# The last chunk of each group is fetched by two queues row by row into the gather buffer (two-hop graph attention, 1 core)

## The chip, the cores and the metric

One core of a Trainium2 chip runs the whole kernel. The metric is the device time of one execution in microseconds. The kernel before took 5359.61 us (median of three runs, 5353.22 to 5373.68).

## What is computed

12500 nodes have 64 features each (`x`). A graph has 212500 edges (200000 drawn ones in both directions and 12500 self loops), each with a head, a tail and one of 64 types. Two hops are made. In a hop every edge gets a logit `e = sum(([emb[head], emb[tail]] @ W) * rel[type])`, a leaky ReLU with slope 0.2, and a softmax over the edges of one head; the node's new value is the weighted sum of the tails' rows plus its own row:

```
e = leaky_relu(sum(concat(emb[head], emb[tail]) @ W * rel_e), 0.2)
alpha = exp(e - segment_max(e)[head]) / segment_sum(...)[head]
emb = segment_sum(emb[tail] * alpha, head) + emb
emb = emb / max(norm(emb), 1e-12);  res = 0.5 * res + emb
```

After the hops the output is the layer norm of `x + res`.

## The kernel before, in words

The kernel first sorts the edges by head (to about 0.77 ms of the span). After that the edges lie in 1760 chunks of 128, which form NGRP = 55 groups of CG = 32 chunks. Each hop runs over the groups; hop 0 lies at about 0.81 to 3.0 ms, hop 1 at 3.1 to 5.28 ms. Between and after them stands a short stage over all nodes.

A group's rows stand in a gather buffer `G` of two halves (`p` = 0 for even, 1 for odd groups). For each chunk, `G[:, p, u, 0:128]` is a one-hot of heads, made by VectorE (L939), and `G[:, p, u, 128:192]` are the 64 features of the chunk's 128 tails, which come from the table `tab[hop]` in memory. In step g:

- GpSimd gathers the tails of group g, one indirect DMA per chunk (L818), and waits at every eighth chunk until ScalarE has scaled the same eight chunks of group g-2 (`sc_ok`). Of the odd groups from the third on it leaves chunk 31 out. The first 24 (hop 0) or 36 (hop 1) chunks are gathered ahead of the hop's block (L119).
- TensorE makes four products per chunk for the logits (L833 to L836) and, for group g-1, the weighted sums (L882, chunks 0 to 31 within u = 12 to 27).
- VectorE waits at every eighth chunk for the gathers (`gath`), multiplies and sums each chunk's row (L954) into a logit, and in between does the softmax bookkeeping of group g-1 (L961 to L978) and adds its sums into `acc` (L995, from u = 14 on).
- ScalarE waits for `dec` (made at u = 6), takes exponentials (L897, L901) and scales the 32 chunks of group g-1 by the weights (L909, L910). Then it is idle till the next step.
- SyncE fetches the small things of a step: types `tb` in two halves, `fp`, `mt`, `lk`, `fd`. It also fetches the 128 rows of the odd groups' chunk 31 one by one: `tails` holds their byte offsets, `reg_load` brings eight of them into registers (L753), and eight DMAs of 256 bytes (L756) write the rows into a tile `own`. This is spread over two steps by `PART`: rows 0 to 23 and 24 to 71 in the even step before, rows 72 to 95 and 96 to 127 in the odd step itself; the 24 stand ahead of the second half of the types, the 48 and 32 behind the wait for `acc_ok` (L794) at the end. ScalarE copies `own` into `G[:, 1, 31, 128:192]` at the end of its odd step (L913, `own_ok`), and VectorE waits for that copy at u = 24.

Steps 0, 1 and 2 are written out; a hardware loop (`Fori`, L726) makes the steps 2i+1 and 2i+2 in one turn (a double step), 26 times in each hop; step 55 is written out behind it. Every engine has its own copy of this loop. In each engine's queue the work runs in the order in which it is written. The list of offsets is made ahead of the hops: VectorE shifts every 64th column of the index table into `spans` (L543), and SyncE writes it to `tails_d` with 4-byte pieces (L262), ahead of `links` and `first_ix` (L264, L265). A hop's block begins when all engines have ended the block before it.

Of the kernel before, what the change touches and what calls it, by code (L numbers as in the profile page):

```python
# [6 lines left out]
def gnn_kernel(nc, x, src, dst, etype, rel, W, out):  # L7
# [3 lines left out]
    L = 128  # L11
# [34 lines left out]
    tails_d = nc.dram_tensor("tails_d", [(COLS // (2 * CG)) * L], i32, kind="Internal").ap()  # L46
# [3 lines left out]
    with ctx:  # L50
# [72 lines left out]
        with ExitStack() as s0:  # L123
# [24 lines left out]
            spans = sb(s0, "spans", [L, COLS // (2 * CG)], i32)  # L148
# [202 lines left out]
            def _(dve):  # L351
# [191 lines left out]
                nc.vector.tensor_scalar(spans[:, :], ix[:, 2 * CG - 1:COLS:2 * CG], (4 * D).bit_length() - 1, None, ALU.logical_shift_left)  # L543
# [117 lines left out]
        sp_turns = sem("sp_turns")  # L661
        own_in = [sem(f"own_in{k}") for k in range(HOPS)]
        own_list, own_ok = sem("own_list"), sem("own_ok")
# [5 lines left out]
        assert NGRP % 2  # L669
        NG = 7  # L670
# [14 lines left out]
        for hop in range(HOPS):  # L685
# [4 lines left out]
            with ExitStack() as s2:  # L690
# [7 lines left out]
                own = sb(s2, f"own{hop}", [L, D])  # L698
                tails = sb(s2, f"tails{hop}", [1, L], i32)
# [43 lines left out]
                PART = [(0, 24), (24, 72), (72, 96), (96, L)]  # L743

                @block.sync
                def _(sp):
                    def fetch_list(k):
                        sp.dma_start(tails[:, :], tails_d[bass.ds(k * L, L)].rearrange("(a l) -> a l", a=1)).then_inc(own_list, 16)

                    def fetch(k, r0, r1):  # L750
                        for r in range(r0, r1, 8):
                            regs = [sp.alloc_register(f"tail{next(serial)}") for _ in range(8)]
                            sp.reg_load(regs, tails[0:1, r:r + 8])  # L753
                            for j, reg in enumerate(regs):
                                at = sp.snap(reg, donate=True, min_val=0, max_val=4 * D * N)
                                sp.dma_start(own[r + j:r + j + 1, :].bitcast(u8), flat[bass.ds(at, 4 * D)].rearrange("(a d) -> a d", a=1)).then_inc(own_in[hop], 16)  # L756
                    flat = tab[hop].rearrange("n d -> (n d)").bitcast(u8)
                    fetch_list(1)
# [3 lines left out]
                    def step(g, p, k, logits, sums):  # L762
# [38 lines left out]
                    sp.wait_ge(own_list, 16 * (hop + 1) * PAIRS)  # L801
                    sp.wait_ge(own_in[hop], 16 * ((PAIRS - 1) * L + PART[1][1]))
# [83 lines left out]
                def _(act):  # L886
                    nc.scalar.copy(psI[:, 0:L], iota[:, :]).then_inc(cst, 1)
                    nc.scalar.copy(acc[:, :], zcol[0:V, 0:1].to_broadcast([V, WIDE])).then_inc(acc0, 1)

                    def step(g, p, k, logits, sums):  # L890
# [20 lines left out]
                        if logits and p and reached(g, 2):  # L911
# [5 lines left out]
                def _(dve):  # L917
# [7 lines left out]
                    def step(g, p, k, logits, sums):  # L925
# [7 lines left out]
                        for u in range(CG):  # L933
                            if logits:
# [17 lines left out]
                                if u % 2 == 0:  # L952
                                    dve.wait_ge(x_ok, X0 + CG * g + u + 2)
# [348 lines left out]
```

## Time and profile before

| what | value |
|---|---|
| median of the timed runs | 5359.61 us (5353.22 to 5373.68) |
| span of the profiled execution | 5367.3 us |
| VectorE busy | 4021.5 us, 75% |
| GpSimd busy | 3359.1 us, 63% |
| TensorE matmul busy | 3012.2 us, 56% |
| ScalarE busy | 1344.7 us, 25% |
| gathers of L818 | 3408, 951 ns each |
| row DMAs of L756 | 6800, issued by SyncE |

The span runs from the first to the last instruction of the profiled execution; its time is this span, and it lies within the timed runs. Register, branch, wait and DMA-issuing instructions aren't counted as busy, so SyncE has no busy time at all in the page; what it does is seen in the timeline of its queue. The chain of waits follows back only the last 85 us of the span, the closing stage, and tells nothing of the loop; for that one reads the groups, the waits and the windows of single double steps.

### The profile page before, as it was taken

To read this page: it belongs to the slowest core of one execution; us is meant where nothing else is said; L and a number is where in the kernel's file an instruction comes from. 1 tells how busy PE (TensorE), PEld (TensorE's weight loads), DVE (VectorE), ACT (ScalarE), POOL (GpSimd) and SP (SyncE) were. 2 spreads that over 40 slices of the span, in tenths; PEclk is the share of its full clock that TensorE was granted. 3 is DMA by queue.
4 is the path that set the end of the run, shared out by engine and by line. 5 is a ranking of instruction groups with operands and counts; after the bars stand their busy time and mean duration, and the time that the engine had idled before them with its cause. 6 is when DMAs were issued, how large, how long until landed. Compare 5 with 4: busy or idle time off the path is not lost. (4 is left out here: it accounts for less than half of the span.)

```text
span 5367.3 us, 117445 instructions
## 1 busy us (share of the span) xinstructions
PE 3012.2 (56%) x23514; PEld 2369.6 (44%) x23525; DVE 4021.5 (75%) x14132; ACT 1344.7 (25%) x5142; POOL 3359.1 (63%) x3581
## 2 busy tenths in 40 slices
PE   4421115666566566665666766666666666656663
PEld 1211104554454454454545445555545545544542
DVE  9999986777777777677677667777777777777776
ACT  3442222122121121221212422121221212212125
POOL 0000017777777777777777267777777777777774
PEclk9655557777777777777777667777776776777776
DMA  3000022212212122221221522222122122122214
GB/s 67 0 0 0 0 35 69 56 52 56 56 52 60 52 56 56 56 55 53 56 56 52 104 61 57 57 56 57 52 56 57 52 60 56 53 56 56 57 52 75
DMA packets 276677, 277.63 MB, mean 52 GB/s; under 512 B 183291, under 2 KB 191761, under 8 KB 276170
## 3 DMA queue, kind: packets, MB, share of 16 engines
q1 hardware_dynamic: 165194, 159.36, 10.3%
q0 software_dynamic: 110976, 113.86, 9.6%
q14 instruction: 477, 3.91, 0.2%
q8 instruction: 30, 0.49, 0.0%
HBM read 256.84 MB, written 16.10 MB: 51 GB/s over the span
## 5 line engine op out<-in xcount | busy, mean ns | idle before, releaser
L818 POOL DMA_INDIRECT G<-rows,ixs x3408 | 3239.9, 951 | 1066.8 <-issue 1003.5
L995 DVE SCALAR_TENSOR_TENSOR acc<-acc,aS,psY 65x128 f32 x3520 | 1206.4, 343 | 827.1 <-PE psY L882 577.4
L833 PE MATMUL psX<-PT,oht 128*128 x3532 | 942.6, 267 | 1266.5 <-DVE logit L954 1123.8
L882 PE MATMUL psY<-G,wr 128*65 128x128 f32 x7040 | 1303.3, 317 | 174.0 <-DVE acc L995 152.6
L954 DVE CUSTOM_DVE_ANT_0 junk<-psX,G 128x192 f32<-128x192 f32 x3520 | 1158.1, 346 | 100.4 <-DMA G<-rows,ixs 51.0
L833 PEld LDWEIGHTS psX<-PT,oht 128*128 128x128 bf16 x3532 | 408.8, 116 | 1550.5 <-issue 1534.5
L882 PEld LDWEIGHTS psY<-G,wr 128*65 128x65 f32 x7040 | 908.2, 165 | 265.0 <-issue 228.1
L836 PE MATMUL psX<-v2lo,oht 128*128 128x128 bf16 x3532 | 951.6, 269 | 0.0
L835 PE MATMUL psX<-v,oht 128*128 128x128 bf16 x3532 | 950.4, 269 | 0.0
L834 PE MATMUL psX<-PTlo,oht 128*128 x3532 | 930.3, 263 | 0.1
L910 ACT ACTIVATE wr<-G,wS 128x64 f32<-128x64 f32 x3520 | 862.9, 334 | 0.0
L897 ACT ACTIVATE arow<-dec 1x32 f32<-1x32 f32 x110 | 25.1, 228 | 2947.1 <-DVE dec L974 2947.1
L119 POOL DMA_INDIRECT G<-rows,ixs x60 | 66.7, 1112 | 866.4 <-DVE ixs L533 766.5
L939 DVE TENSOR_TENSOR G<-psI,offs 128x1024 f32<-128x1024 f32 x440 | 534.0, 1214 | 2.0
L836 PEld LDWEIGHTS psX<-v2lo,oht 128*128 128x128 bf16 x3532 | 440.7, 125 | 0.0
L834 PEld LDWEIGHTS psX<-PTlo,oht 128*128 128x128 bf16 x3532 | 412.8, 117 | 41.5
L835 PEld LDWEIGHTS psX<-v,oht 128*128 128x128 bf16 x3532 | 419.9, 119 | 0.0
L954 DVE DVE_READ_ACCUMULATOR2_ANT logit<- 128x1 f32 x3520 | 273.6, 78 | 0.0
L922 DVE TENSOR_SCALAR oht<-tb,tcol 128x1024 bf16<-128x1024 bf16 x444 | 230.3, 519 | 56.8 <-DVE G L939 17.3
L342 PE MATMUL psK<-identb,keys 128*128 128x128 bf16 x322 | 38.7, 310 | 353.5 <-DVEq L452 353.5
L342 PEld LDWEIGHTS psK<-identb,keys 128*128 128x128 bf16 x322 | 33.2, 161 | 363.0 <-DVEq L452 362.9
L618 ACT COPY held<-pay 128x896 f32<-128x896 f32 (+3 forms) x123 | 113.7, 926 | 317.3 <-DVE pay L423 272.4
(184 smaller groups left out, 2580.4 us busy)
## 6 DMA issues: line engine op xcount, KB each, us to landing
tb<-types_lin SPq DMA_DIRECT2D x222, 512.0 KB
own<-rows SPq DMA_DIRECT2D x6800, 0.2 KB
G<-rows,ixs POOLq DMA_INDIRECT x3468
G<-rows SPq DMA_DIRECT2D x28, 224.0 KB, 4.8
res<-rows SPq DMA_DIRECT2D x28, 224.0 KB, 4.8
mt<-marks_d SPq DMA_DIRECT2D x110, 48.1 KB
rows<-G SPq DMA_DIRECT2D x2, 1568.0 KB, 12.4
rows<-G SPq DMA_DIRECT2D x14, 224.0 KB, 3.9
```

The source lines that it names most:

```text
L618: last = nc.scalar.copy(aside(o, n, fold), lo(pay))
L818: nc.gpsimd.indirect_dma_start(G[:, p, u, L:L + D], None, tab[hop], bass.IndirectOffsetOnAxis(ap=ixs[:, p, u:u + 1], axis=0)).then_inc(gat ...
L833: nc.tensor.matmul(x[:, 0:L], piece, PT[:, bass.ds(first, L)], start=True, stop=False)
L834: nc.tensor.matmul(x[:, 0:L], piece, PTlo[:, bass.ds(first, L)], start=False, stop=True)
L835: nc.tensor.matmul(x[:, L:2 * L], piece, v2[:, :], start=True, stop=False)
L836: nc.tensor.matmul(x[:, L:2 * L], piece, v2lo[:, :], start=False, stop=True).then_inc(x_ok, 1)
L882: nc.tensor.matmul(psY[:, v % 8, :], wr[:, v // 16, v % 16, :], G[:, pq, v, 0:L], start=True, stop=True).then_inc(y_ok, 1)
L910: nc.scalar.activation(wr[:, h, v % 16, 0:D], G[:, pq, v, L:L + D], ACT.Copy, scale=wS[:, pq, v:v + 1]).then_inc(sc_ok, 1)
L922: nc.vector.tensor_scalar(oht[:, piece, :, :].rearrange("t a e -> t (a e)"), tb[:, half, off:off + 8 * L], tcol[:, :], None, ALU.is_equal) ...
L939: link(nc.vector.tensor_tensor(G[:, p, u:u + 8, 0:L], psI[:, 0:L].unsqueeze(1).to_broadcast([L, 8, L]), offs[:, bass.ds(CG * g + u, 8)].un ...
L954: nc.vector.tensor_tensor_reduce(junk[:, u % 8, :], psX[:, u % 8, 0:L + D], G[:, p, u, :], 1.0, 0.0, ALU.mult, ALU.add, logit[:, p, u:u + ...
L995: nc.vector.scalar_tensor_tensor(spot, spot, aS[:, pq, v:v + 1], psY[:, v % 8, :], ALU.mult, ALU.add).then_inc(acc_ok, 1)
```

## The change

Chunk 31 of every group from the third on (g >= 2, even ones too) now comes row by row, and straight into `G[:, p, 31, 128:192]`. The tile `own`, its semaphores and ScalarE's copy go. SyncE issues rows 0 to 79 of every such group (32 ahead of the second half of the types, behind a wait that ScalarE has scaled all of group g-2, and 48 at the end of the step); ScalarE issues rows 80 to 127 at the beginning of its step, ahead of its wait for `dec`. Each has an offset list of its own with two halves. Registers are loaded sixteen at a time instead of eight. GpSimd leaves chunk 31 out in even groups too. VectorE waits for both issuers' rows at u = 31. The list `tails_d` holds an entry for each group instead of each second.

```diff
-    tails_d = nc.dram_tensor("tails_d", [(COLS // (2 * CG)) * L], i32, kind="Internal").ap()
+    tails_d = nc.dram_tensor("tails_d", [(COLS // CG) * L], i32, kind="Internal").ap()
...
-                nc.vector.tensor_scalar(spans[:, :], ix[:, 2 * CG - 1:COLS:2 * CG], (4 * D).bit_length() - 1, None, ALU.logical_shift_left)
+                nc.vector.tensor_scalar(spans[:, :], ix[:, CG - 1:COLS:CG], (4 * D).bit_length() - 1, None, ALU.logical_shift_left)
...
+                def row_loads(eng, offsets, p, r0, r1, landed):
+                    for r in range(r0, r1, 16):
+                        regs = [eng.alloc_register(f"tail{next(serial)}") for _ in range(16)]
+                        eng.reg_load(regs, offsets[0:1, p, r:r + 16])
+                        for j, reg in enumerate(regs):
+                            at = eng.snap(reg, donate=True, min_val=0, max_val=4 * D * N)
+                            eng.dma_start(G[r + j:r + j + 1, p, CG - 1, L:L + D].bitcast(u8), flat[bass.ds(at, 4 * D)].rearrange("(a d) -> a d", a=1)).then_inc(landed, 16)
...
-                        if p == 0 and reached(g, 2):
-                            sp.wait_ge(own_list, 16 * (hop * PAIRS + k))
+                        if reached(g, 2):
+                            sp.wait_ge(sp_list[p], 16 * (LISTS[p] + k))
                             sp.sem_inc(sp_turns, 1)
-                            if hop or reached(g, 3):
-                                sp.wait_ge(own_ok, hop * (PAIRS - 1) + k - 1)
+                            sp.wait_ge(sc_ok, C0 + CG * (g - 1))
                             sp.sem_inc(sp_turns, 1)
-                        if reached(g, 2):
-                            fetch(k, *PART[2 * p])
+                            row_loads(sp, tails, p, 0, 32, sp_rows[hop][p])
...
-                            fetch(k, *PART[2 * p + 1])
-                            if p:
-                                fetch_list(k + 1)
+                            row_loads(sp, tails, p, 32, SPR, sp_rows[hop][p])
+                            fetch_list(g + 1, 1 - p)
...
-                            if not reached(g, 2) and CG * g + u < EARLY[hop] or p and u == CG - 1 and reached(g, 2):
+                            if not reached(g, 2) and CG * g + u < EARLY[hop] or u == CG - 1 and reached(g, 2):
...
+                        if logits and reached(g, 2):
+                            act.wait_ge(act_list[p], 16 * (LISTS[p] + k))
+                            act.sem_inc(act_turns, 1)
+                            act.wait_ge(sc_ok, C0 + CG * (g - 1))
+                            act.sem_inc(act_turns, 1)
+                            row_loads(act, tailsA, p, SPR, L, act_rows[hop][p])
+                            fetch_list(g + 1, 1 - p)
                         act.wait_ge(d_ok, G0 + q + 1)
...
-                        if logits and p and reached(g, 2):
-                            act.wait_ge(own_in[hop], 16 * L * k)
-                            nc.scalar.copy(G[:, p, CG - 1, L:L + D], own[:, :]).then_inc(own_ok, 1)
...
-                                    if p and j == 3:
-                                        dve.wait_ge(gath[p][j], hop * (128 + 112 * (PAIRS - 1)) + 128 + 112 * k)
-                                        if reached(g, 2):
-                                            dve.wait_ge(own_ok, hop * (PAIRS - 1) + k)
+                                    if j == 3:
+                                        dve.wait_ge(gath[p][j], hop * (128 + 112 * (USES[p] - 1)) + 128 + 112 * k)
...
+                                if u == CG - 1 and reached(g, 2):
+                                    dve.wait_ge(sp_rows[hop][p], 16 * SPR * k)
+                                    dve.wait_ge(act_rows[hop][p], 16 * (L - SPR) * k)
```

## Rows read from the trace of the kernel before

**Rows 1.** The page: span, busy us by engine, and its costliest group.

```profile
span 5367.3 us, 117445 instructions
PE 3012.2 (56%) x23514; PEld 2369.6 (44%) x23525; DVE 4021.5 (75%) x14132; ACT 1344.7 (25%) x5142; POOL 3359.1 (63%) x3581
L818 POOL DMA_INDIRECT G<-rows,ixs x3408 | 3239.9, 951 | 1066.8 <-issue 1003.5
```

**Rows 2.** Waits in the whole run: us in total, times, longest us.

```profile
POOL G L818 <- issue: 1003.5, 3290, 0.3
...
DVE junk L954 <- DMA G<-rows,ixs: 51.0, 52, 4.0
```

**Rows 3.** Windows: start and end, length, busy us of the engines, PEclk, DMA.

```profile
1905.60:1984.90 79.30, 49.32 (x404) 40.30 (x404) 56.92 (x233) 17.03 (x75) 60.03 (x63) 0.73 0.20 55
...
3135.70:3171.40 35.70, 23.97 (x216) 19.21 (x213) 28.26 (x117) 8.45 (x37) 27.02 (x29) 0.80 0.23 65
3171.40:3207.20 35.80, 25.06 (x202) 20.57 (x202) 28.07 (x116) 8.45 (x37) 27.11 (x29) 0.73 0.22 59
...
4190.00:4269.00 79.00, 47.53 (x404) 38.50 (x404) 57.06 (x234) 17.03 (x75) 59.81 (x63) 0.76 0.20 56
```

**Rows 4.** Timeline of VectorE, its waits for chunks in one double step each.

```profile
1914.44 0.36 DVE L954 CUSTOM_DVE_ANT_0 junk<-psX,G 128x192 f32<-128x192 f32 x1 [0.33 <-PE psX L836]
1924.55 0.36 DVE L954 CUSTOM_DVE_ANT_0 junk<-psX,G 128x192 f32<-128x192 f32 x1 [0.38 <-DMA G<-rows,ixs]
...
4200.20 0.36 DVE L954 CUSTOM_DVE_ANT_0 junk<-psX,G 128x192 f32<-128x192 f32 x1 [1.42 <-DMA G<-rows,ixs]
4250.23 0.36 DVE L954 CUSTOM_DVE_ANT_0 junk<-psX,G 128x192 f32<-128x192 f32 x1 [0.26 <-DMA G<-rows,ixs]
...
4255.22 0.36 DVE L954 CUSTOM_DVE_ANT_0 junk<-psX,G 128x192 f32<-128x192 f32 x1 [0.16 <-PE psX L836]
```

**Rows 5.** Timeline of VectorE at the return of the loop, hops 0 and 1.

```profile
1945.50 0.19 DVE L930 SCALAR_TENSOR_TENSOR logit<-logit 128x32 f32<-128x32 f32 x1 [2.34 <-issue]
1947.79 0.23 DVE L932 COPY ixs<-ix 128x32 int32 x1 [2.10 <-issue]
...
4231.19 0.19 DVE L930 SCALAR_TENSOR_TENSOR logit<-logit 128x32 f32<-128x32 f32 x1 [2.44 <-issue]
...
4231.55 1.22 DVE L939 TENSOR_TENSOR G<-psI,offs 128x1024 f32<-128x1024 f32 x1
4233.40 0.49 DVE L922 TENSOR_SCALAR oht<-tb,tcol 128x1024 bf16<-128x1024 bf16 x1 [0.63 <-DVE G L939]
```

**Rows 6.** The page, instruction queue: packets, MB, share.

```profile
q14 instruction: 477, 3.91, 0.2%
```

**Rows 7.** SyncE's waits in 1905.6 to 1984.9 us, and its timeline.

```profile
SPq L774 <- ACT G L913: 7.8, 1, 7.8
SPq L794 <- DVE acc L995: 7.2, 2, 4.6
SPq L778 <- DVE oht L922: 0.8, 1, 0.8
SPq L771 <- DMA tails<-tails_d: 0.3, 1, 0.3
...
1925.05 1.19 SPq L756 DMA_DIRECT2D own<-rows  x4
1943.97 13.09 SPq L756 DMA_DIRECT2D own<-rows  x32
...
1967.30 9.40 SPq L756 DMA_DIRECT2D own<-rows  x24
```

**Rows 8.** Register loads of SyncE and TensorE: duration ns min/median/max.

```profile
L753 SPq TENSOR_LOAD <-tails x850: 685/783/983, 844.3 to 5235.7; - x170
...
L827 PEldq TENSOR_LOAD <-fp x882: 534/812/1013, 818.4 to 5248.7; - x177
```

**Rows 9.** Timeline of ScalarE, its idle time ahead of L897.

```profile
1912.22 0.23 ACT L897 ACTIVATE arow<-dec 1x32 f32<-1x32 f32 x1 [25.02 <-DVE dec L974]
...
1954.47 0.23 ACT L897 ACTIVATE arow<-dec 1x32 f32<-1x32 f32 x1 [29.99 <-DVE dec L974]
...
1962.38 3.92 ACT L910 ACTIVATE wr<-G,wS 128x64 f32<-128x64 f32 x16
```

**Rows 10.** Timeline ahead of hop 0.

```profile
787.70 1.92 SPq L262 DMA_DIRECT2D tails_d<-spans  x1
789.66 8.03 SPq L264 DMA_DIRECT2D links<-chain  x1
797.74 0.39 SPq L265 DMA_DIRECT2D first_ix<-chix  x1
...
809.68 0.94 POOL L119 DMA_INDIRECT G<-rows,ixs  x1 [0.30 <-issue]
813.59 0.24 SPq L748 DMA_DIRECT2D tails<-tails_d  x1
```

**Rows 11.** The page: DMA issues, count, KB each, us to landing.

```profile
rows<-res SPq DMA_DIRECT2D x14, 224.0 KB, 3.0
```

More of the change, by code:

```diff
@@ L147, in gnn_kernel @@
             firstb = sb(s0, "firstb", [L, CHUNKS])
-            spans = sb(s0, "spans", [L, COLS // (2 * CG)], i32)
+            spans = sb(s0, "spans", [L, COLS // CG], i32)
             eT = sb(s0, "eT", [D, 4 * L])
@@ L660, in gnn_kernel @@
         hop_n = sem("hop_n")
-        sp_turns = sem("sp_turns")
-        own_in = [sem(f"own_in{k}") for k in range(HOPS)]
-        own_list, own_ok = sem("own_list"), sem("own_ok")
+        sp_turns, act_turns = sem("sp_turns"), sem("act_turns")
+        sp_rows, act_rows = ([[sem(f"{n}{k}{p}") for p in range(2)] for k in range(HOPS)] for n in ("sp_rows", "act_rows"))
+        sp_list, act_list = ([sem(f"{n}{p}") for p in range(2)] for n in ("sp_list", "act_list"))
         pe_turns, dve_turns, pool_turns = sem("pe_turns"), sem("dve_turns"), sem("pool_turns")
@@ L669, in gnn_kernel @@
         assert NGRP % 2
+        SPR = 80
         NG = 7
@@ L697, in gnn_kernel @@
                 fd = sb(s2, f"fd{hop}", [1, 2, CG], i32)
-                own = sb(s2, f"own{hop}", [L, D])
-                tails = sb(s2, f"tails{hop}", [1, L], i32)
+                tails = sb(s2, f"tails{hop}", [1, 2, L], i32)
+                tailsA = sb(s2, f"tailsA{hop}", [1, 2, L], i32)
                 logit = sb(s2, f"logit{hop}", [L, 2, CG])
@@ L742, in gnn_kernel, with fetch_list @@
                 HL = CG // 2 * L
-                PART = [(0, 24), (24, 72), (72, 96), (96, L)]
+                LISTS = [hop * (USES[0] - 1), hop * USES[1]]
+                flat = tab[hop].rearrange("n d -> (n d)").bitcast(u8)
+                def row_loads(eng, offsets, p, r0, r1, landed):
[5 more added lines that the diff above has]
+                            eng.dma_start(G[r + j:r + j + 1, p, CG - 1, L:L + D].bitcast(u8), flat[bass.ds(at, 4 * D)].rearrange("(a d) -> a d", a=1)).then_inc(landed, 16)
                 @block.sync
                 def _(sp):
[L747 to L758, printed above, removed]
+                    def fetch_list(g, p):
+                        sp.dma_start(tails[0:1, p, :], tails_d[bass.ds(g * L, L)].rearrange("(a l) -> a l", a=1)).then_inc(sp_list[p], 16)
+                    fetch_list(2, 0)
                     sp.dma_start(tb[:, 0, :], types_lin[0:HL].partition_broadcast(2 * T)).then_inc(tbl[0], 16)
@@ L796, in step @@
                         if reached(g, 2):
-                            fetch(k, *PART[2 * p + 1])
-                            if p:
-                                fetch_list(k + 1)
+                            row_loads(sp, tails, p, 32, SPR, sp_rows[hop][p])
+                            fetch_list(g + 1, 1 - p)
                     steps(sp, step)
-                    sp.wait_ge(own_list, 16 * (hop + 1) * PAIRS)
-                    sp.wait_ge(own_in[hop], 16 * ((PAIRS - 1) * L + PART[1][1]))
+                    for p in range(2):
+                        sp.wait_ge(sp_list[p], 16 * (LISTS[p] + USES[p] - 1 + p))
+                        sp.wait_ge(sp_rows[hop][p], 16 * SPR * (USES[p] - 1))
                 @block.gpsimd
@@ L888, in _, with fetch_list @@
                     nc.scalar.copy(acc[:, :], zcol[0:V, 0:1].to_broadcast([V, WIDE])).then_inc(acc0, 1)
+                    def fetch_list(g, p):
+                        act.dma_start(tailsA[0:1, p, SPR:L], tails_d[bass.ds(g * L + SPR, L - SPR)].rearrange("(a l) -> a l", a=1)).then_inc(act_list[p], 16)
+                    fetch_list(2, 0)
                     def step(g, p, k, logits, sums):
@@ L910, in step @@
                             nc.scalar.activation(wr[:, h, v % 16, 0:D], G[:, pq, v, L:L + D], ACT.Copy, scale=wS[:, pq, v:v + 1]).then_inc(sc_ok, 1)
-                        if logits and p and reached(g, 2):
-                            act.wait_ge(own_in[hop], 16 * L * k)
-                            nc.scalar.copy(G[:, p, CG - 1, L:L + D], own[:, :]).then_inc(own_ok, 1)
                     steps(act, step)
+                    for p in range(2):
+                        act.wait_ge(act_list[p], 16 * (LISTS[p] + USES[p] - 1 + p))
+                        act.wait_ge(act_rows[hop][p], 16 * (L - SPR) * (USES[p] - 1))
                 @block.vector
```

## The prediction

> **What bounds the kernel now.** I began with the page's busy shares [rows 1]. VectorE is busy for 75% of the span and GpSimd for 63%, so neither share looks like a limit. The next view, the groups of instructions, says otherwise for GpSimd: its 3408 gathers take 951 ns each, and the idle time ahead of them is 1066.8 us, of which 1003.5 is "issue" in 3290 pieces of at most 0.3 us [rows 1, 2]. A gather therefore starts every 0.951 + 0.305 = 1.256 us, and GpSimd hardly ever waits for anything. A double step (one turn of the loop, two groups) holds 63 gathers: 63 x 1.256 = 79.1 us. The windows of one double step in each hop are 79.3 and 79.0 us [rows 3]. In the first two steps of hop 1, when 36 chunks had been gathered ahead, a step takes 35.7 and 35.8 us at about the same granted clock (0.80 and 0.73 against 0.73) [rows 3]. So GpSimd's issue paces the loop, and the rest of the kernel could go faster.
>
> How much faster is the question. The waits of VectorE for gathered rows sum to only 51.0 us in the whole run, 52 waits [rows 2]. In the double step of hop 0 they are 0.38 us (the 0.33 ahead of chunk 8, put down to PE, I count with it), in that of hop 1 1.7 us, of which 1.42 is one wait [rows 4]. The other 3 us per double step go elsewhere: at the return of the loop VectorE stands still with no releaser in the profile ("issue"), 2.34 and then 2.10 us in hop 0, 2.44 and then 0.63 us in hop 1 [rows 5]. The same source lines run in both hops; what differs is where the code lies. The second stall comes three instructions behind the loop's head in hop 0 (ahead of the copy of L932) and some six later in hop 1 (ahead of L922, behind a 1.22 us operation that covers part of it). I read both as instruction fetch: code comes in packets of 3.91 MB / 477 = 8.2 KB [rows 6], the loop's first packet is fetched after the branch, and a second stall follows where that packet ends soon behind the head. The Trainium skill (Runtime: NRT & Kernel Launch, "Instruction fetch mechanics") says that prefetch is sequential and that a taken branch outside the current window stalls for a fetch; by that rule every return of a long body costs a fetch, and the trace agrees with 2.3 to 2.4 us each.
>
> So VectorE's own pace is 79.3 - 0.7 = 78.6 us per double step in hop 0 and 79.0 - 1.7 = 77.3 in hop 1, against GpSimd's 79.1. Two engines are close to the limit, not one.
>
> **The change part by part.**
>
> GpSimd loses one gather per double step (chunk 31 of the even groups, that of the odd ones was gone already): 62 x 1.256 = 77.9 us. It is 1.2 us faster, 62 us over the 52 double steps, and no more than this can come of it unless something else also gets shorter.
>
> VectorE gets two waits at chunk 31 of every group from the third on, and loses the own_ok wait at chunk 24 of the odd ones. Both new waits should be long satisfied (below). Their price is issue: one or two sequencer instructions each step. Bounds: nothing, since VectorE's operations of 0.27 us pitch leave room for them, to about 0.1 us per step by the pieces of 0.16 us that appear behind such waits [rows 4]. I take 0.1 per double step.
>
> These instructions also move the code. Ahead of the loop of hop 0 lies one more (group 2 has the two waits, and an instruction carries one); inside the loop about three more; ahead of hop 1's loop therefore about five in all. The packet ends stay, the loop heads come later, so the end comes sooner behind the head: from three instructions to two in hop 0, where the stall stays at about 2.1 us, and from nine to about four in hop 1, which puts it ahead of the 1.22 us operation of L939 that covers it now [rows 5]. Bounds for hop 1: 0.63 us as now, to 2.10 as hop 0 shows. I take 2.0, so +1.3 us per double step there. VectorE's own pace is then 78.7 in hop 0 and 77.3 + 1.3 + 0.1 = 78.7 in hop 1. Both are above GpSimd's 77.9, so VectorE sets the end. What is late next is VectorE itself, and GpSimd begins to wait for ScalarE's scaling.
>
> SyncE issues 160 rows per double step instead of 128. It waits 7.8 + 7.2 + 0.8 + 0.3 = 16.1 of 79.3 us now [rows 7], so it works 63.2. A run of 24 rows with two register loads inside takes 9.39 or 9.40 us, one of 32 with three 13.09 [rows 7]; four rows take 1.19, so the pitch is (1.19 - 0.23) / 3 = 0.32 us, and a load adds (9.39 - 23 x 0.32 - 0.23) / 2 = 0.9. Added: 32 rows x 0.32 = 10.3. Removed: 16 loads of eight registers x 0.9 = 14.4. Added: 10 loads of sixteen. Such a load isn't in the trace. From below it costs as much as one of eight, 0.9; from above, as two, 1.8. TensorE's loads of two and six registers take 534 and 812 ns [rows 8], 70 ns per register; eight more on top of 0.9 make 1.46, and SyncE's 783 ns for eight allow a slope of at most 98. I take 1.4, so 14.0. A list more per double step with its wait 0.8, and a longer body that may be fetched anew at its return, 2.4. Sum: 63.2 + 10.3 - 14.4 + 14.0 + 0.8 + 2.4 = 76.3 us, under 78.7. The rows' waits stand at fixed points of the step (the end of ScalarE's scaling, 1962.38 + 3.92 - 1945.5 = 20.8 us into the step [rows 5, 9], and the last sum of L995), and between these come 32 rows (13 us) and 48 rows (20 us), which fit. Everything behind the rows in SyncE's order (the types, marks, links and firsts) is fetched about half a step or more ahead of its use, so a lag up to some 15 us is harmless, as long as it doesn't grow.
> The same page of the Trainium skill has about 200 ns per register for a bulk load. By that the ten loads would take 32 us and SyncE's double step about 96; the trace has 783 ns for eight, 98 per register, so I give this no chance.
>
> ScalarE issues 48 rows per step and loses the copy. It is idle 25.02 and 29.99 us between its last scaling and L897 [rows 9]. Its issue of a DMA isn't in the trace; by SyncE's pitch 48 x 0.32 = 15.4, three loads 4.2, list and waits 0.6, together 20.2 us, and a fetch of its longer body 2.4 in the odd step, where the idle time is 29.99. It fits, with 4.8 us to spare. Bounds of one row: 0.26 us (the 0.23 of the DMA and its register) to 0.42, at which the cover is gone; beyond it each 0.1 us costs 4.8 us per step, since TensorE's weights and VectorE's sums are queued behind L897. The rows themselves are small (256 B); transfers of 224 KB land 3.0 us after their issue [rows 11], so the last of SyncE's lands by some 25 us into the step and ScalarE's earlier, and chunk 31 is the last of the step, at 35 us or later.
>
> Before the loop: the list of offsets doubles. Its DMA of 4-byte pieces took 1.92 us to issue, and the next, small one 8.03 us, queued behind it [rows 10]. The hop begins when both this chain and GpSimd's early gathers are done; the gathers ended at 810.6 and the hop began at 813.6. The list's chain ended close to the gathers (first_ix left at 797.7). Bounds: nothing to 1.92 + 8.03 = 10; I take 3 us, as the issue alone doubles.
>
> **Sum.** Hop 0: (79.1 - 78.7) x 26 = 10 us gained. Hop 1: (79.1 - 78.7) x 26 = 10. Begin: 3 lost. Net 17, of the span of 5367.3 us, which lies 7.7 above the median of the timed runs and among them (5353 to 5374); I take the same 17 from the median: 5359.6 - 17 = 5343, rounded to 5344.
>
> **Rivals.**
> A, the code doesn't move as I count, or its stall is covered in hop 1. For it: the shift is a count of a few instructions. Against: from nine, any shift of two to eight loses the cover. Then hop 1 runs at GpSimd's 77.9: 26 x 1.2 = 31, with hop 0 at 78.6 13 to 18 and 3 lost: 5359.6 - 45 = 5315. Should the end pass the head in hop 0, its 2.1 us go as well and both hops run at 77.9: 5359.6 - 62 + 3 = 5300.
> B, SyncE becomes the bound: slower than before. The point is a sixteen-register load that adds 1.6 us or more (76.3 + 10 x 0.28 = 79.1), or two issuers of DMAs that slow each other. At 1.8 SyncE needs 80.3, +1.2 per double step, 62 us less the lag of about 15 per hop, plus 3: 5395. With rows at 0.36 us instead of 0.32 on top, 6.4 more per double step: 5395 + 52 x 6.4 = 5730. For it: it has only 3% to spare. Against: the slope of [rows 8].
> C, ScalarE is late for L897. From 0.42 us per row on; at 0.45, 1.4 us late in the even step alone, 36 us per hop and 5359.6 + 72 - 17 = 5415. For it: no DMA of ScalarE's is in the trace. Against: simple sequencer work runs alike on both.
> D, the gather never limited and nothing changes: 5363. Against it stands the unbroken issue of GpSimd.
>
> **Chances.** Forecast 42%, A 30%, B 14%, C 7%, D 7%. The likeliest case's own range is 5325 to 5362. For 8 in 10 it must reach to A and to the near end of B and C: 5298 to 5410. About 0.5% (27 us) is what a measurement here can tell from none. Faster than that: A and a fifth of the forecast, 0.38; slower: B, C but for their nearest ends, 0.20; within: 0.42.
>
> **What would show it.** GpSimd: 3354 gathers of 951 ns, and for the first time gaps above 0.3 us ahead of them. VectorE at the return: a stall of about 2 us ahead of L932 in hop 0 and ahead of L939 in hop 1; if hop 1 keeps 0.63, A holds. Its waits for gathered rows near zero. No wait at chunk 31. SyncE's waits per double step 2 to 3 us; zero would be B, with its last rows later in each step. ScalarE's idle time ahead of L897 5 and 7 us; zero would be C. A double step of 78.7 us in both hops. Wrong would make it most likely the code's place or the loads of sixteen.

## The result, and the profile after

The changed kernel takes 5387.1 us (median of 13 runs, 5366.8 to 5400.9) against 5359.6 of the kernel before (13 runs beside it, 5351.3 to 5374.2). The ratio is 1.0038, with a 95% interval of 1.0026 to 1.005: slower by about 20 us by the ratio (the medians lie 27.5 us apart), where I had forecast 17 us faster. That lies inside the range, but the sign is wrong.

The page of the kernel after, against [rows 1, 6]:

```profile
span 5369.4 us, 132050 instructions
...
L817 POOL DMA_INDIRECT G<-rows,ixs x3354 | 3187.8, 950 | 1095.7 <-issue 955.7
...
q14 instruction: 858, 7.03, 0.4%
```

The change did what it says: 54 gathers fewer, at the same 950 ns. The last line shows what came with it: the queue that fetches instructions moved 858 packets instead of 477, still of 8.2 KB each.

Where the waits went, in the whole run (us, times, longest), after against [rows 2]:

```profile
DVE ixs L942 <- issue: 141.9, 51, 3.9
DVE logit L940 <- issue: 139.0, 50, 3.4
...
POOL G L817 <- ACT wr L920: 118.0, 205, 2.9
```

The same view of the kernel before, for GpSimd's wait and VectorE's two stalls:

```profile
DVE logit L930 <- issue: 128.2, 50, 3.6
...
DVE ixs L932 <- issue: 54.3, 26, 2.4
...
POOL G L818 <- ACT wr L910: 35.4, 116, 0.3
```

VectorE waits for no gathered rows any more (51.0 us before). GpSimd now waits 118 us for ScalarE's scaling (35.4 before, and none over 0.3), which is its way of waiting for VectorE, since ScalarE scales what VectorE's `dec` releases. So the limit did move from GpSimd to VectorE. But VectorE's own stalls without a releaser grew. The first, at L940, is 139 us where L930 had 128. The second, at L942, now occurs in both hops, 51 times, and sums to 142, where L932 had 26 and 54.

The double steps, after against [rows 3] (start and end, length, busy us of PE, PEld, VectorE, ScalarE, GpSimd, granted clock, DMA share, GB/s), and last the stage between the hops, in which the table of nodes is rebuilt:

```profile
1923.20:2002.40 79.20, 48.54 (x404) 39.74 (x404) 56.84 (x233) 16.91 (x74) 58.97 (x62) 0.73 0.22 56
4193.00:4272.60 79.60, 48.62 (x404) 39.44 (x404) 56.72 (x232) 16.90 (x74) 58.43 (x62) 0.73 0.23 56
3015.40:3119.30 103.90, 76.24 (x319) 41.55 (x320) 68.12 (x140) 64.09 (x247) 40.68 (x42) 0.70 0.74 149
```

and that stage before:

```profile
2997.00:3121.00 124.00, 101.99 (x316) 50.11 (x321) 67.92 (x140) 63.88 (x247) 41.17 (x41) 0.51 0.62 124
```

One double step tells little, so I averaged 25 of the 26 turns of a hop (the last, which ends in the written-out step, is left out). Before they are 79.21 and 78.92 us, after 79.45 and 79.10. From the first sum over a chunk to the last, hop 0 takes 2181.4 us (2176.0 before) and hop 1 2164.6 (2161.1): +5.4 and +3.5. Hop 0's first chunk starts at 833.8 us instead of 820.8: +13.0. Together +22, close to what the timed runs show. The two profiled spans differ by 2 only, because in the stage between the hops TensorE was granted 0.70 of its clock in this execution and 0.51 in that of before: 104 against 124 us. The change doesn't touch that stage. Over all kernels of this study it took 104 to 125 us; a comparison of two spans has to take it out first.

VectorE at the return of the loop, in hop 0 and in hop 1, after against [rows 5] (start, duration, in brackets the idle time before it):

```profile
1962.53 0.20 DVE L940 SCALAR_TENSOR_TENSOR logit<-logit 128x32 f32<-128x32 f32 x1 [2.66 <-issue]
1965.32 0.18 DVE L942 COPY ixs<-ix 128x32 int32 x1 [2.59 <-issue]
...
4232.12 0.19 DVE L940 SCALAR_TENSOR_TENSOR logit<-logit 128x32 f32<-128x32 f32 x1 [2.69 <-issue]
4235.72 0.18 DVE L942 COPY ixs<-ix 128x32 int32 x1 [3.40 <-issue]
```

Both hops now stall twice in the open, 5.25 us in hop 0 (4.44 before) and 6.09 in hop 1 (3.07 before). Over the 25 returns of a hop the second stall averages 2.81 us in hop 0 (2.16 before) and 2.85 in hop 1, and the first 2.79 (2.46) and 2.77 (2.67).

The register loads and row transfers of both engines (count, ns min/median/max, when), against [rows 8]:

```profile
L750 SPq TENSOR_LOAD <-tails x530: 1132/1231/1322, 870.6 to 5235.8; - x177
L750 ACTq TENSOR_LOAD <-tailsA x318: 1183/1298/1374, 870.6 to 5217.6; - x159
...
L753 SPq DMA_DIRECT2D G<-rows x8480: 224/228/469, 871.9 to 5242.0; - x198
L753 ACTq DMA_DIRECT2D G<-rows x5088: 213/214/558, 871.9 to 5223.8; - x196
```

ScalarE in an even step, its 48 rows, its list and the head of its next chain, against [rows 9]:

```profile
1972.04 0.23 ACT L907 ACTIVATE arow<-dec 1x32 f32<-1x32 f32 x1 [30.49 <-DVE dec L985]
...
1985.26 18.62 ACTq L753 DMA_DIRECT2D G<-rows  x48
2004.06 0.21 ACTq L890 DMA_DIRECT2D tailsA<-tails_d  x1
2008.95 0.23 ACT L907 ACTIVATE arow<-dec 1x32 f32<-1x32 f32 x1 [25.07 <-DVE dec L985]
```

Its rows and list end 4.7 us before it is needed. Its idle time ahead of L907 reads as before, 25.07 and 30.49 us, because issuing a DMA doesn't count as busy; the idle 5 and 7 us that I had named as a sign can't be read from that figure.

The timeline ahead of hop 0, against [rows 10]:

```profile
788.17 1.92 SPq L262 DMA_DIRECT2D tails_d<-spans  x1
790.13 20.30 SPq L264 DMA_DIRECT2D links<-chain  x1
...
826.13 0.24 SPq L758 DMA_DIRECT2D tails<-tails_d  x1
```

The DMA behind the longer list held SyncE for 20.3 us instead of 8.0, and the hop began at 826.1 instead of 813.6. This kernel's start is the latest of all: its first chunk starts at 833.8 us, in the six other kernels with this list stored in the same way between 826.3 and 829.6, and in the three with the short list between 820.8 and 822.9. The usual price is nearer 7 us than 13.

### The profile page after: what moved, and what is told of

The parts are those of the page before. It is cut to its first block and busy times, and to the rows that moved or that the text cites. A ratio compares the mean times of both kernels' runs of the same rounds, so it can differ in the third digit from the quotient of the medians.

```text
span 5369.4 us, 132050 instructions
## 1 busy us (share of the span) xinstructions
PE 2979.1 (55%) x23525; PEld 2358.1 (44%) x23525; DVE 4010.9 (75%) x14132; ACT 1338.1 (25%) x5090; POOL 3308.9 (62%) x3527
## 3 DMA queue, kind: packets, MB, share of 16 engines
q1 hardware_dynamic: 172246, 159.84, 10.7%
## 5 line engine op out<-in xcount | busy, mean ns | idle before, releaser
L817 POOL DMA_INDIRECT G<-rows,ixs x3354 | 3187.8, 950 | 1095.7 <-issue 955.7
L907 ACT ACTIVATE arow<-dec 1x32 f32<-1x32 f32 x110 | 25.1, 228 | 3007.5 <-DVE dec L985 3007.5
L119 POOL DMA_INDIRECT G<-rows,ixs x60 | 68.6, 1143 | 878.7 <-DVE ixs L533 766.9
L932 DVE TENSOR_SCALAR oht<-tb,tcol 128x1024 bf16<-128x1024 bf16 x444 | 228.4, 515 | 42.4 <-DMA tb<-types_lin 8.2
```

The lines of the kernel that those rows point to most:

```text
L817: nc.gpsimd.indirect_dma_start(G[:, p, u, L:L + D], None, tab[hop], bass.IndirectOffsetOnAxis(ap=ixs[:, p, u:u + 1], axis=0)).then_inc(gat ...
L932: nc.vector.tensor_scalar(oht[:, piece, :, :].rearrange("t a e -> t (a e)"), tb[:, half, off:off + 8 * L], tcol[:, :], None, ALU.is_equal) ...
```

## The experiments

Two questions: what do VectorE's stalls cost and where do they come from, and what does the start cost? The theory was that the place of VectorE's code decides where it stalls, and that these stalls set the pace of the loop; the rival was that something of the change itself (SyncE, ScalarE, their rows) does. A filler below is one instruction more ahead of VectorE's loop in hop 0, which moves its code by one place in both hops and does no work.

**Six fillers in the kernel after** (after_pad).

```diff
+                    for _ in range((6, 0)[hop]):
+                        dve.sem_inc(filler, 1)
                     steps(dve, step, link, 22)
```

> The changed kernel with six filler instructions (increments of an unused semaphore) on VectorE ahead of each hop's steps in hop 0, so that the loop heads of both hops lie just behind a packet end instead of two or one instructions ahead of it. Theory (place of the code): the second stall at the return, 2.6 to 2.8 us ahead of L942 in both hops, goes; VectorE then needs about 76.7 us per double step and GpSimd's 62 gathers x 1.256 = 77.9 set the pace, against 79.4 and 79.1 now. 26 x 1.5 + 26 x 1.2 = 70 us less than the changed kernel, 5387 - 70 = 5317. Rival (the added waits or the row DMAs cost VectorE the time, wherever its code lies): nothing changes, 5387.

Measured: 5283.9 us, ratio to before 0.986 (0.9837 to 0.9883), more than I had expected. Timeline of VectorE at the return, waits and windows of this kernel:

```profile
1972.74 0.19 DVE L941 SCALAR_TENSOR_TENSOR logit<-logit 128x32 f32<-128x32 f32 x1
1972.86 0.18 DVE L943 COPY ixs<-ix 128x32 int32 x1
1972.99 1.23 DVE L950 TENSOR_TENSOR G<-psI,offs 128x1024 f32<-128x1024 f32 x1
```

```profile
POOL G L818 <- issue: 984.9, 3227, 0.3
...
POOL G L818 <- ACT wr L921: 38.1, 125, 0.3
```

```profile
1894.50:1972.70 78.20, 48.56 (x404) 39.93 (x404) 56.97 (x232) 16.90 (x74) 59.24 (x63) 0.74 0.23 60
4145.10:4222.40 77.30, 48.77 (x404) 39.61 (x404) 56.74 (x232) 16.90 (x74) 58.43 (x62) 0.74 0.23 57
```

L941, L943 and L950 follow each other with nothing between: the second stall is gone in both hops. The first remains, 3.2 and 2.9 us on average. The double steps average 77.83 and 77.65 us. That is GpSimd's own pace: 62 gathers at a pitch of 1.253 us are 77.7, and its waits never exceed 0.3 us. So the gain that the change had made possible was there, behind VectorE's stall. The kernel after took 103 us more by the medians and 95 by the ratios to the kernel before (1.0038 - 0.986). Of this the traces show 86: hop 0 2138.8 (-43), hop 1 2126.0 (-39), and a start 5 us earlier, which I can't explain by the edit. The rest is less than the swing of the stage between the hops.

**Fourteen fillers in the kernel before** (before_pad). The same edit with 14.

> The kernel before with fourteen filler instructions on VectorE ahead of hop 0's steps, which moves the loop heads of both hops behind a packet end. Theory: the second stalls (2.10 and 0.63 us) go, VectorE would need 76.5 us per double step, but GpSimd's 63 gathers hold the pace at 79.1, so the time stays within 10 us of the kernel before, and VectorE's waits for gathered rows grow from 51 us to about 130. Rival (VectorE's second stall is itself what paces the kernel before): 2.1 x 26 + 0.6 x 26 = 70 us faster.

Measured: 5349.9 us, 0.9984 (0.9969 to 0.9998). Its waits:

```profile
DVE logit L931 <- issue: 129.0, 50, 4.1
...
DVE junk L955 <- DMA G<-rows,ixs: 103.3, 133, 4.0
```

The second stall is gone from the list, and the waits for gathered rows went from 51.0 to 103.3. Double steps: 79.18 and 78.92, as before. Without the change GpSimd takes back what VectorE no longer loses. In hop 1 the 0.63 us ahead of L922 are gone as well. The fillers alone are worth almost nothing (0.9984), the change alone costs (1.0038), and together they gain 1.4%.

**One filler in the kernel after** (after_pad1). The same edit with 1.

> The changed kernel with one filler instruction on VectorE ahead of hop 0's steps instead of six. Counted from the packet ends that the two traces fix, hop 0's loop head then lies one instruction ahead of a packet end and hop 1's exactly on one. Theory (place of the code, to the instruction): hop 0 keeps its second stall of 2.6 to 2.8 us ahead of L942 and its double step of 79.4, hop 1 loses it and runs at 77.7, so about half of the gain of the six fillers: 5387 - 40 = 5347. Rival (the fillers help in another way, by their number or the delay at the hop's start): both hops alike, all of the gain or none of it.

Measured: 5395.2 us, 1.005 (1.0032 to 1.0067). My expectation missed. VectorE's timeline, hop 0 and then hop 1:

```profile
1961.08 0.19 DVE L941 SCALAR_TENSOR_TENSOR logit<-logit 128x32 f32<-128x32 f32 x1 [6.90 <-issue]
...
4015.78 0.19 DVE L941 SCALAR_TENSOR_TENSOR logit<-logit 128x32 f32<-128x32 f32 x1 [2.74 <-issue]
4018.91 0.40 DVE L943 COPY ixs<-ix 128x32 int32 x1 [2.94 <-issue]
```

One filler moved the second stall by exactly one instruction in each hop. In hop 0 it came ahead of L941 and merges there with the first. In hop 1 it moved from the copy to the register instruction ahead of it. So in the kernel after the packet ends two instructions behind the head in hop 0 and three in hop 1; three fillers should be the fewest that clear both (not run; six do). My expectation for hop 1 was two off. The stall follows the code instruction by instruction, while nothing but the place of VectorE's code was changed. That, and the packets of the instruction queue in the trace, show that it is instruction fetch. In the kernel before, one such packet starts in every one of the 25 second stalls of hop 0; the view of the DMA queues for 1945.7 to 1947.2 us, inside the stall of [rows 5], has

```profile
q14 instruction: 1, 0.01, 1.5%
```

Where the stall is short, this packet starts 0.3 us into it, and VectorE goes on 1.7 to 1.8 us after the packet's start.

**A list that is quick to store** (after_list). The list is stored as it lies in SBUF, and each group's part is read with a stride.

```diff
-                sp.dma_start(tails_d.rearrange("(k l) -> l k", l=L), spans[:, :], ...)
+                sp.dma_start(tails_d.rearrange("(l k) -> l k", l=L), spans[:, :])
...
-                        sp.dma_start(tails[0:1, p, :], tails_d[bass.ds(g * L, L)]...)
+                        sp.dma_start(tails[0:1, p, :], tails_d.rearrange("(l k) -> k l", l=L)[bass.ds(g, 1), :], ...)
```

> The changed kernel with the list of offsets stored as it lies in SBUF (one contiguous piece of 224 bytes per partition) instead of turned in 7168 pieces of 4 bytes; the two queues read their 80 or 128 and 48 entries as 4-byte pieces with a stride instead. Theory (the doubled list holds up the start of hop 0): the 20.3 us issue ahead of the links falls under 1 us and hop 0 begins about 13 us earlier, with GpSimd's early gathers as the next limit: 5387 - 13 to 16 = 5372. Rival (the start is held by something else): no change.

Measured: 5362.1 us, 0.9999 (0.9983 to 1.0014). The start:

```profile
788.46 1.93 SPq L262 DMA_DIRECT2D tails_d<-spans  x1
790.44 1.23 SPq L264 DMA_DIRECT2D links<-chain  x1
```

L264 is held for 1.23 us instead of 20.30, and the first chunk starts at 823.1, 10.7 us earlier. The loops moved too (79.73 and 78.66), so its time isn't that of the list alone. In hop 1 the second stall is back at 2.15 us, in hop 0 it is 3.10; this matters below.

**The doubled list in the kernel before** (before_list2). The list has an entry for every group, of which only every second is read.

```diff
-    tails_d = nc.dram_tensor("tails_d", [(COLS // (2 * CG)) * L], ...)
+    tails_d = nc.dram_tensor("tails_d", [(COLS // CG) * L], ...)
...
-                        sp.dma_start(tails[:, :], tails_d[bass.ds(k * L, L)]...)
+                        sp.dma_start(tails[:, :], tails_d[bass.ds(k * 2 * L + L, L)]...)
```

> The kernel before with the list of the changed kernel: 7168 pieces of 4 bytes instead of 3584, of which only every second group's are read. Nothing else differs. Theory: hop 0 begins about 13 us later (813.6 to 826.1 in the traces), 5360 + 13 = 5373. Rival: the list's issue is hidden behind the early gathers and costs 0 to 3 us, as the prediction had it.

Measured: 5362.2 us, 1.0002 (0.9988 to 1.0016), which tells nothing at this size. The start:

```profile
790.00 16.91 SPq L264 DMA_DIRECT2D links<-chain  x1
```

16.91 instead of 8.03 us, and the first chunk at 826.3, 5.5 us later than before. The loops stayed (79.24 and 78.92). So the list costs 5.5 us in this trace, against 13.0 in that of the changed kernel.

**Both cures on the kernel after** (after_pad_list): six fillers and the quick list.

> The changed kernel with both mends: six fillers and the list stored contiguously. Theory: the two don't touch each other, 5284 - 10 to 13 = 5273, and the double steps stay at 77.7. Rival: the strided reading of the lists puts off the rows or lengthens SyncE's round (it has 2 to 4 us to spare), and the double step grows above 78.

Measured: 5324.5 us, 0.9925 (0.9908 to 0.9942): 40 us worse than the fillers alone, as the rival had it. Its waits:

```profile
DVE oht L933 <- DMA tb<-types_lin: 51.7, 67, 4.4
...
DVE junk L966 <- DMA G<-rows: 31.9, 35, 1.9
```

Here SyncE is the bound: VectorE waits for the types and the rows that SyncE fetches, and the double step is 78.5 us in both hops. The strided read of the list takes 0.57 to 0.61 us to issue instead of 0.23, and SyncE waits 58.8 us for lists in the whole run instead of 31.7. So SyncE can become the bound, as rival B of the prediction had it, though by another way than B named: not by slow register loads or by two issuers that slow each other, but by a slower read of the list. At 77.7 us per double step SyncE has nothing to spare.

**72 rows for SyncE, 56 for ScalarE** (pad_72, on six fillers), and the same with the quick list (best72).

```diff
-        SPR = 80
+        SPR = 72
...
+                        n = min(16, r1 - r)
```

> The changed kernel with the six fillers, and with SyncE issuing 72 rows and ScalarE 56 (their last register load takes eight). In the trace of the six fillers SyncE never waited but for its lists (0.5 us in 80), and GpSimd's 62 gathers x 1.253 = 77.7 us were as long as the double step. Theory (SyncE and GpSimd are level there): taking eight rows a step off SyncE frees 6 us per double step and brings nothing, 5284 as with the fillers alone, or up to 10 us less. ScalarE's idle time ahead of L908 stays about 25 us by the releaser but its last row moves 2.8 us nearer to it, with some 4 to 5 us to spare now. Rival (SyncE alone sets the pace with the fillers): the double step falls below 77.4, 10 us or more. Second rival (ScalarE is then late): slower than 5284.

> The same with the list stored contiguously as well. With the fillers and the list together the double step had grown from 77.7 to 78.5 us; VectorE waited 51.7 us for types that SyncE fetches, and 31.9 for rows. Theory (SyncE is the bound there, since reading a list with a stride takes it 0.6 instead of 0.23 us and lands later): with 72 rows SyncE has time again, the double step returns to 77.7, and the earlier start stays: 5284 - 10 = 5274, less than with the fillers and the list alone (5324) by 50. Rival (the strided reading itself disturbs the other transfers): it stays near 5320.

Measured: 5288.8 us, 0.9861 (0.9836 to 0.9886), and 5280.0 us, 0.9855 (0.9832 to 0.9879). SyncE's waits in 80 us of pad_72's hop 0:

```profile
SPq L795 <- DVE acc L1008: 5.1, 2, 2.7
SPq L776 <- ACT wr L922: 4.6, 2, 3.6
```

SyncE has 10 us of waits per double step again, but the step stays at 77.81 and 77.79, since GpSimd paces it. With that room the quick list no longer costs the loop anything (77.89 and 77.58) and the first chunk starts at 821.9. best72 is the best version found, 1.45% faster than the kernel before; its lead over pad_72 and after_pad is within their intervals.

**What made the stalls longer.** Three more kernels put parts of the change into the kernel before. before_actcode lengthens ScalarE's loop from 88 to 296 instructions with 104 fillers per step. before_actrows lets ScalarE fetch 48 rows per step into a tile that nobody reads, with the doubled list. before_both adds 32 fillers to each SyncE step, so that its loop has 397 instructions as in the kernel after (333 before).

```diff
+                        if logits and reached(g, 2):
+                            for _ in range(104):
+                                act.sem_inc(filler, 1)
```

```diff
+                            for r in range(SPR, L, 16):
+                                regs = [act.alloc_register(...) for _ in range(16)]
+                                act.reg_load(regs, tailsA[0:1, p, r:r + 16])
+                                ...
+                                    act.dma_start(spare[r + j:r + j + 1, p, :]..., flatA[bass.ds(at, 4 * D)]...)
```

```diff
                         if reached(g, 2):
+                            for _ in range(32):
+                                sp.sem_inc(sp_turns, 1)
                             fetch(k, *PART[2 * p + 1])
```

> The kernel before with 104 filler instructions in each of ScalarE's steps, about as many as the row loads of the changed kernel, but no DMA: ScalarE's loop grows from 88 to about 296 instructions and has its code fetched anew in each turn. They take some 7 us of its 25 us of idle time. Theory (the code fetches of several engines at one moment hold each other up): VectorE's first stall at the return grows from 2.4 to 2.7 us as in the changed kernel, and the second from 2.1 to about 2.6; hop 0's double step grows by up to 0.5 us, 0 to 15 us in all. Rival (the row DMAs are what lengthens the stalls, or nothing but chance): the stalls stay at 2.35 and 2.10.

> The kernel before, in which ScalarE in addition issues 48 row DMAs per step at the place of the changed kernel, into a tile that nobody reads, with its own lists (and the doubled list, as in the changed kernel). VectorE's code and place are those of before. With fillers instead of DMAs the stalls at the return had stayed at 2.29 and 2.02 us in hop 0. Theory (the row DMAs of a second queue slow the fetch of VectorE's code): they grow to 2.6 to 2.8 us, 5 to 15 us in all beside the 5 of the list. Rival (they don't; the difference lies with SyncE's longer loop, whose return falls beside VectorE's): 2.3 and 2.1 as before.

> As the last one (the kernel before, with 48 idle row DMAs per step on ScalarE and the doubled list), and in addition 32 filler instructions in each of SyncE's steps ahead of its last rows, so that SyncE's loop has 397 instructions instead of 333, as the changed kernel has, and is fetched anew at its return in hop 0 too. SyncE has 16 us to spare per double step and the fillers take about 4. Theory (several engines that fetch code at one time hold VectorE's second packet up): the second stall in hop 0 grows from 2.07 towards 2.7 us, the double step of hop 0 from 79.2 to at most 79.7, 5366 + 0 to 13. Rival: it stays at 2.1 and 5366; then what lengthens the stalls of the changed kernel is left open.

Measured: 5364.8 us (1.0003, 0.999 to 1.0015), 5366.1 (1.0012, 0.9998 to 1.0027) and 5385.4 (1.0018, 0.9998 to 1.0038). VectorE's second stall with ScalarE's rows alone, and then with SyncE's longer loop as well:

```profile
DVE ixs L962 <- issue: 54.0, 26, 2.4
```

```profile
DVE ixs L964 <- issue: 72.9, 26, 3.6
```

ScalarE's code and its rows leave the second stall at 54 us, that is 2.1 each, as in the kernel before. The 32 fillers in SyncE's steps lift it to 72.9 / 26 = 2.8 us, the size of the kernel after, and the double step of hop 0 from 79.2 to 79.5. So something of SyncE lengthens the stall. My theory was that code fetches of several engines hold each other up: in before_both, as in the kernel after, SyncE is fetched anew at its return in hop 0 (2.6 us between its branch and the next instruction, 0.25 in the kernel before). The traces speak against that reading in three ways. SyncE's return lies 16 us ahead of VectorE's (13 in before_both), so its stall is long over when VectorE's begins. In hop 1 SyncE is fetched anew in the kernel before as well (2.5 us). And in hop 1 of after_list it is fetched anew, with the same long loop, while VectorE's second stall is only 2.15 us.

What does go with the longer stall is SyncE's large transfer of the types (512 KB). In before_both and in the kernel after, this DMA lies later in SyncE's step. Its issue in the kernel before and then in the kernel after, where the second stalls begin at 1945.69 and 1962.73:

```profile
1937.94 0.36 SPq L779 DMA_DIRECT2D tb<-types_lin  x1
...
1960.43 0.36 SPq L778 DMA_DIRECT2D tb<-types_lin  x1
```

The first 1.5 us of one second stall each (window, busy us of the engines, granted clock, then the busy share of the DMA engines and GB/s), for the kernel before and before_actrows, then before_both, the kernel after (hop 1), and after_list in hop 0 and hop 1:

```profile
1945.70:1947.20 1.50, 0.82 (x5) 0.55 (x5) 0.00 (x0) 0.00 (x0) 1.07 (x2) 0.50 0.12 28
1954.50:1956.00 1.50, 0.82 (x5) 0.55 (x5) 0.01 (x1) 0.00 (x0) 1.09 (x2) 0.50 0.14 28
...
1956.60:1958.10 1.50, 0.82 (x5) 0.55 (x5) 0.02 (x1) 0.00 (x0) 1.19 (x2) 0.50 0.76 224
4232.30:4233.80 1.50, 0.82 (x5) 0.55 (x5) 0.02 (x1) 0.00 (x0) 1.20 (x2) 0.50 0.75 266
1952.70:1954.20 1.50, 0.82 (x5) 0.55 (x5) 0.00 (x0) 0.00 (x0) 1.20 (x2) 0.50 0.68 199
4228.20:4229.70 1.50, 0.82 (x5) 0.55 (x5) 0.00 (x0) 0.00 (x0) 1.20 (x2) 0.50 0.22 37
```

The stalls that these windows open last 2.10 and 2.10, then 2.51, 3.40, 2.79 and 2.25 us. Over the 250 second stalls in ten traces of a hop (hop 0 of the kernel before, before_list2, before_actcode, before_actrows and before_both, both hops of the kernel after and of after_list, hop 1 of after_pad1; 25 returns each) the two cases hardly overlap: in the 120 where the types were issued less than 4 us ahead, the stall is 2.28 to 3.93 us, 2.96 on average; in the 130 where they were issued 5 us or more ahead, it is 1.99 to 2.51, 2.14 on average. What grows is the time until VectorE's packet starts, from 0.3 us to as much as 2.0. So the longer second stall goes with the types' transfer, which fills the DMA engines just when VectorE's packet is due. No run moves this transfer alone, so that it is the cause is argued and not shown. It doesn't explain the first stall, which in hop 0 averages 2.8 to 3.2 us in every kernel with the change where it stands by itself and 2.4 to 2.5 in the kernels made from that of before. That holds for pad_72 too, where SyncE shows no gap at its return in hop 0 (0.25 us) and the DMA engines are busy for 0.15 of the stall.

## Why the prediction was wrong

**GpSimd: right.** 62 gathers per double step at 1.25 us; 77.7 us when nothing else holds it, against the 77.9 forecast. Its waits appeared where I had said.

**VectorE sets the end: right; how long it takes: wrong.** This is the first step that failed, "the stall stays at about 2.1 us" in hop 0 and "I take 2.0" for hop 1. The second stall did come out from behind its cover in hop 1. But it averages 2.8 us in both hops, and the first one went from 2.5 to 2.8 in hop 0. In both hops that is about 1 us per double step above my figures. Against it stands that VectorE's waits for rows are gone. The result is 79.45 and 79.10 where I had 78.7 in both: instead of 20 us gained, 9 lost. I had bounded the stall by the sizes that the kernel before shows. I had also written that a lag of up to some 15 us is harmless for what stands behind the rows in SyncE's order. For the use of the types that is so, as VectorE hardly waits for them (8.2 us in the whole run). But the lag put their transfer just ahead of VectorE's second stall: issued 2.7 and 2.5 us before it on average, where in hop 0 of the kernel before it was 7.6. By the counts above a stall with the types so near is 3.0 us on average and one without 2.1. My reading of the code's place was one instruction off in hop 1 (three behind the head, not four), which changed nothing here.

One reading of the rows was loose as well. I put the 0.63 us ahead of L922 in hop 1 down to "issue", while the row names L939 as releaser. That these are fetch all the same is borne out by before_pad, where a shift of the code alone removes them.

The rule of the Trainium skill that I named (Runtime: NRT & Kernel Launch, "Instruction fetch mechanics": a taken branch outside the window stalls for a fetch) agrees with VectorE's traces: each of the 25 taken branches of a hop is followed by a stall of at least 2.3 us in all kernels, the entry into the loop by one of 0.03 to 0.04.

**SyncE: right.** The load of sixteen took 1.23 us; with the gap behind it, it costs what I had taken, and 10 of them replace 16 of eight. Its waits are 1.6 to 4.8 us in nine stretches of 80 us over both hops and almost nothing in two more, where I had 2 to 3, and it wasn't late: VectorE begins to wait for it only when the step is near 77.7 (after_pad_list). The same section of the Trainium skill has about 200 ns per register; here 1231 / 16 = 77 ns, and the measurement decides. (By that figure my own sum gives 94 us and not the 96 that I wrote: 76.3 - 14.0 + 32.)

**ScalarE: right.** 48 rows in 18.6 us with their loads, 4.7 us to spare where I had 4.8. Rival C fell.

**The start: the second step that failed.** "I take 3 us, as the issue alone doubles", with 10 as the upper bound. It is 13.0 in the profiled execution, 5.5 with the list alone and about 7 over all kernels. The issue itself didn't double (1.92 us in both); the DMA behind it did more than that, from 8.0 to 20.3 us. I had taken the 8 us of the row as no more than a bound for the added half. after_list shows that it is the shape of the store and not its size: 1.23 us for the same bytes.

**The sum.** Forecast -10 -10 +3 = -17. Measured in the trace +5.4 +3.5 +13.0 = +22, and by the timed runs +20 (0.0038 x 5360). An estimate from these figures: had the second stalls kept their 2.1 us, 0.7 us less per double step would be 36 us over both hops, and the loops would have gained some 27 us where I had 20.

**The rivals.** A was the one to look at: with the stall out of the way both hops do run at GpSimd's pace, and I had 5300 for it; after_pad has 5284. But it took instructions ahead of the loop that the change didn't bring, so in the kernel as changed A didn't occur. B didn't occur in the kernel as changed either, but SyncE becomes the bound as soon as VectorE's second stall is gone and SyncE's list is slower. D, too, is refuted: before_pad alone gains nothing and after_pad 1.4%, so the gather did limit.

Open stays whether moving the types' transfer alone would shorten the second stall, what lengthened the first, why the start of the changed kernel was some 5 us later than that of others with the same list, and the list's price in timed runs, which is below what they can tell.

## What to carry to other kernels

Where two engines are within a per cent of each other, work taken from one shows nothing until the other's stall is gone as well: look for the second one in the "issue" waits, not only in waits for data. In a loop like VectorE's here (some 465 instructions), each return cost 2.4 to 3.2 us of fetching on average, and 2.1 to 3.1 more when a code packet ended a few instructions behind the loop's head. A few instructions ahead of the loop move that end, and it is worth trying each time such a kernel is edited. When a change moves a DMA issuer's work in time, look at what its large transfers now stand beside, and not only at whether their data come in time: here the stall was long where one had been issued in the last 4 us.

## What was not expected of the hardware

- A store made of 4-byte pieces (a transposed list) takes 1.92 us to issue but holds the next DMA of its engine: 8.0 us, and 16.9 and 20.3 with twice as many pieces. The same bytes stored in longer runs: 1.2 us.
- VectorE's second fetch stall isn't a constant: 2.14 us on average when a transfer of 512 KB was issued 5 us or more ahead of it, 2.96 when less than 4 us.
- The length of a loop alone doesn't say whether it stalls at its return: SyncE's of 338 instructions does (2.5 us, hop 1 of the kernel before), its loop of 365 doesn't (0.25 us, hop 0 of pad_72).
- A register load of sixteen takes 1231 ns on SyncE and 1298 on ScalarE, against 783 for eight on SyncE: 56 ns for each further register there. A row's transfer of 256 B takes 228 ns to issue on SyncE and 214 on ScalarE, also while both do so.
- The stage between the hops takes 104 to 125 us in kernels that are alike there: 104 to 105 with a mean granted clock of 0.69 to 0.70 of TensorE's full one, 110 to 115 with 0.59 to 0.64, 124 to 125 with 0.51 to 0.53.
